# Writing the layer-norm statistics' elementwise output of phase A to a tile of its own, with the waits adjusted

## The chip, the cores and the metric

The kernel runs on the 8 cores of one Trainium2 chip. Each core computes 2 of the 16 sequences on its own; the cores exchange nothing. The metric is the device time of the slowest core, in microseconds (us).

## The reference

For each sequence x of 2048 tokens by 1024 channels:

```python
xn  = layernorm(x)                                   # no scale, no shift, eps 1e-5
q   = xn @ q_w.T + q_b                               # 16 heads of 64
xd  = conv1d(xn, conv_w, stride=2, pad=1) + conv_b   # per channel, 1024 rows left
k,v = xd @ k_w.T + k_b, xd @ v_w.T + v_b
att = softmax(q k^T / 8) v ;  a = att @ out_w.T + out_b
e   = argmax(xn @ W_router)                          # 4 experts
h   = gelu(xn @ W1[e] + b1[e])                       # 4096 wide
f   = layernorm(h @ Wo + bo + xn) * ln_gamma + ln_beta
out = x + a + f
```

## The kernel before

The program is written out by hand. `E.emit(engine, instruction, waits, incs)` appends an instruction to one engine's list; each engine runs its list in the order of emission, and three counting semaphores order the engines against each other: `sT` counts TensorE's steps, `sSC` ScalarE's, `sV` VectorE's. A wait is a pair of semaphore and value, and a wait with value 0 is dropped.

Each core goes through its two sequences, b = 0 and b = 1 (called batch 0 and batch 1 here), one after the other, in three phases, with a barrier of all engines ahead of each:

- **Phase A** (`phaseA`) normalizes x, transposes it to `xnT` (bf16, channels on the partitions) and computes the router's masks. It walks over the 2048 tokens in 8 steps (`kpair`) of two tiles of 128 tokens. The arena is an f32 buffer of 6 x 1024 columns: columns 0 to 2 D and 4 D to 6 D are the two x slots (`xsl`, taken in turn, `par`), columns 2 D to 4 D are `xn`.
- **Phase C** (`phaseC`) makes the depthwise convolution on VectorE (L427 to L442), then the Q, K and V projections on TensorE, whose weights are brought by four loads from GpSimd's queue (`load_w`, L418) into one slot, then attention over four blocks of 512 queries (scores L666, exponentials L675, values L574, reciprocals L587), each block closed by the output projection (L627).
- **Phase B** (`phaseB`) computes all four experts' first layer (L942, GELU L951), selects by mask, the second layer (L1006), and the second layer norm and the sum.

One step of phase A is, in order of emission:

1. SyncE issues the load of 1 MB of x (L272) once the slot is free.
2. ScalarE makes the statistics: for each of the two tiles an Identity (L284) and a Square (L288) over 1024 columns, each with `accum_out`, which adds up the row into `stats`. Only the sums are used. The elementwise output goes to `xn`, where it is overwritten later.
3. VectorE computes mean and variance (L295, L299, L302, L307), ScalarE takes Ln and Exp (L312, L316) for 1/sqrt, VectorE writes the normalized tiles to `xn` (L323, two instructions).
4. For each of the two tiles TensorE does 8 transposes (L338) out of `xn`, ScalarE copies each twice out of PSUM (L345 as bf16 to `xnT`, L348 as f32 to `xnT32`), and TensorE does the router's matmuls on `xnT32` (L358).
5. VectorE copies the logits (L366) and computes the masks of the four experts by 20 small comparisons and products (L374, L378, L381, L386, L391).
6. In batch 0 alone, GpSimd's queue takes 6 "casts" per step (`drain_cast(6)`): a load of a piece of W1 into `castslot` with conversion to bf16 (L235) and a store of it to a scratch tensor in HBM (L239). There are 128 in all, 48 of them emitted in phase A, and the load of the Q weights stands behind these 48 in the queue.

The first statistics instruction of a step carries the waits `w0` (L280 to L283). Since it writes to `xn`, it waits for the transposes and the router of the step before (`m_tr_done`) and for the last mask of the step before (`m_masks_prev`), among others.

`stats` has 16 columns, 8 for each parity of the step. The masks use columns 4 to 7 of their parity as scratch.

Of the kernel before, what the change touches and what calls it, by code (L numbers as in the profile page):

```python
# [7 lines left out]
F32 = mybir.dt.float32  # L8
BF16 = mybir.dt.bfloat16
AF = mybir.ActivationFunctionType  # L10
# [4 lines left out]
D = 1024  # L15
# [73 lines left out]
def build_nc(seq=2048, nb=2, debug=False):  # L89
# [8 lines left out]
    nc = bass.Bass("TRN2", target_bir_lowering=False)  # L98
# [25 lines left out]
    def mksem(name):  # L124
        return Sem(st.enter_context(nc.semaphore(name)), name)
# [5 lines left out]
    sX = [mksem(f"sX{i}") for i in range(2)]  # L131
# [6 lines left out]
    sT = mksem("sT")  # L138
    sSC = mksem("sSC")
    sV = mksem("sV")  # L140
# [30 lines left out]
    mark = {  # L171
        "xnT_free": 0,
        "masksT_free": 0,
        "attn_free": 0,
        "arena_fin": 0,
        "ones_v": 0,
        "A_sc": 0,
        "A_v": 0,
        "wslot": 0,
# [67 lines left out]
    def phaseA(b):  # L247
        barrier(extra=[(sCONST, mark["consts"])])
        ctxA = contextlib.ExitStack()
# [2 lines left out]
        ps_r = ctxA.enter_context(nc.psum_tensor(f"psA_r_{b}", [128, 2 * NE], F32))  # L252
        ps_mt = ctxA.enter_context(nc.psum_tensor(f"psA_mt_{b}", [128, 128], F32))
        xnT32 = ctxA.enter_context(nc.sbuf_tensor(f"xnT32_{b}", [128, CC, 128], F32))
        ptr = [ptr0, ptr1]
        m_masks_prev = 0
        m_router_prev = 0
        m_evac = [0] * (2 * CC)
        NTOT = nb * NT
        xsl = [arena[:, 0:2 * D], arena[:, 4 * D:6 * D]]  # L260
        xn = arena[:, 2 * D:4 * D]
        m_xslot_free = [0, 0]
        m_stats_free = [0, 0]
        m_tr_done = 0
        for kpair in range(NT // 2):
            t0 = 2 * kpair
            g0 = b * NT + t0
            par = kpair % 2
# [6 lines left out]
                waits=[(sV, m_xslot_free[par]), (sV, mark["arena_fin"]),  # L275
                       (sOU[0], sOU[0].n), (sOU[1], sOU[1].n)],
                incs=[(sX[par], 16)])
            mx = sX[par].n
            for a in range(2):
                w0 = ([(sX[par], mx), (sSC, m_stats_free[par]), (sV, m_masks_prev),  # L280
                       (sT, m_tr_done), (sV, mark["arena_fin"] if kpair < 2 else 0),
                       (sT, mark["xnT_free"] if kpair < 2 else 0)]
                      if a == 0 else [(sSC, sSC.n)])  # L283
                E.emit("scalar", lambda s, xb_=xb, a_=a, so_=so: s.activation(  # L284
                    xn[:, a_ * D:(a_ + 1) * D], xb_[:, a_ * D:(a_ + 1) * D], AF.Identity,
                    accum_out=stats[:, so_ + a_:so_ + a_ + 1]),
                    waits=w0, incs=[(sSC, 1)])
                E.emit("scalar", lambda s, xb_=xb, a_=a, so_=so: s.activation(  # L288
                    xn[:, a_ * D:(a_ + 1) * D], xb_[:, a_ * D:(a_ + 1) * D], AF.Square,
                    accum_out=stats[:, so_ + 2 + a_:so_ + 3 + a_]),  # L290
                    waits=[(sSC, sSC.n)], incs=[(sSC, 1)])
            ms0 = sSC.n
# [4 lines left out]
                waits=[(sSC, ms0)], incs=[(sV, 1)])  # L297
# [3 lines left out]
                waits=[(sSC, ms0)], incs=[(sV, 1)])  # L301
# [3 lines left out]
                waits=[(sV, mv4)], incs=[(sV, 1)])  # L305
# [4 lines left out]
                waits=[(sV, mv6)], incs=[(sV, 1)])  # L310
            mv7 = sV.n
            E.emit("scalar", lambda s, so_=so: s.activation(  # L312
                stats[:, so_ + 6:so_ + 8], stats[:, so_ + 4:so_ + 6], AF.Ln, bias=cst[:, 0:1]),
                waits=[(sV, mv7), (sV, m_masks_prev)], incs=[(sSC, 1)])
            ms1 = sSC.n
            E.emit("scalar", lambda s, so_=so, g_=g0: s.activation(  # L316
                murstd[:, NTOT + g_:NTOT + g_ + 2], stats[:, so_ + 6:so_ + 8],
# [1 line left out]
                waits=[(sSC, ms1)], incs=[(sSC, 1)])  # L319
            ms2 = sSC.n  # L320
            m_stats_free[par] = ms2
            for a in range(2):
# [4 lines left out]
                    waits=[(sSC, ms2) if a == 0 else (sV, 0),  # L327
                           (sT, m_tr_done) if a == 0 else (sV, 0)],
                    incs=[(sV, 1)])
# [3 lines left out]
            for a in range(2):  # L333
                t = t0 + a
                for cc in range(CC):
# [5 lines left out]
                        waits=[(sV, m_xn), (sSC, m_evac[ci - 2]),  # L341
                               (sT, mark["xnT_free"] if (kpair == 0 and ci == 0) else 0)],
                        incs=[(sT, 1)])
# [3 lines left out]
                        waits=[(sT, mtr)], incs=[(sSC, 1)])  # L347
                    E.emit("scalar", lambda s, cc_=cc, tp_=tp: s.copy(  # L348
                        xnT32[:, cc_, :], ptr[tp_][:, :]),
                        waits=[(sT, m_router_prev2 or m_router_prev)], incs=[(sSC, 1)])  # L350
                    m_evac[ci] = sSC.n
                for cc in range(CC):
                    ci = a * CC + cc
                    w = [(sSC, m_evac[ci])]
                    if cc == 0:
# [4 lines left out]
                           waits=w, incs=[(sT, 1)] if cc == CC - 1 else ())  # L360
                if a == 0:
# [5 lines left out]
                waits=[(sT, m_router_prev), (sV, m_masks_prev), (sSC, ms2),  # L367
                       (sT, mark["masksT_free"] if kpair == 0 else 0)],
                incs=[(sV, 1)])
            m_lgt = sV.n  # L370
            for e in range(NE):
# [5 lines left out]
                    waits=[(sV, m_lgt), (sV, mprev)])  # L377
# [6 lines left out]
                    incs=[(sV, 1)])  # L384
# [4 lines left out]
                    waits=[(sV, mc)], incs=[(sV, 1)])  # L389
# [4 lines left out]
                    waits=[(sV, mc2)], incs=[(sV, 1)])  # L394
                mprev = sV.n
            m_masks_prev = sV.n
            m_tr_done = sT.n
            if b == 0:
                drain_cast(6)
# [637 lines left out]
    for b in range(nb):  # L1037
        phaseA(b)
        phaseC(b, n_scr_total)
        if b == 0:  # L1040
            cast_ctx.close()
        phaseB(b, n_scr_total)
# [34 lines left out]
```

How the kernel before makes its waits and increments, by code:

```python
    def run(self, eng_name, eng):  # L44
        for fn, waits, incs in self.ops[eng_name]:
            for s, v in waits:
                eng.wait_ge(s.h, v)
            instr = fn(eng) if fn is not None else None
            for s, k in incs:
                instr.then_inc(s.h, k)
```

## Time and profile before

| | us |
|---|---|
| median of the 2 runs shown | 4950.45 |
| the 2 runs | 4911.0 and 4989.9 |
| the profiled execution | 4916.84 |
| its span, first to last instruction, on the slowest core (core 7) | 4915.2 |
| spans of the 8 cores | 4869.0 to 4915.2 |
| TensorE busy on that core | 3784.1 (77%) |
| VectorE busy | 1969.1 (40%) |
| ScalarE busy | 1606.6 (33%) |
| GpSimd busy | 181.5 (4%) |

The page describes one profiled execution on its slowest core. Busy times overlap between engines and are averages over very different phases, so the sum of a change is made from the stretch that it touches. All times of an instruction are counted from the start of the span. "Releaser" is the instruction whose completion ended a wait, as inferred from the semaphores. PEclk is the granted clock of TensorE as a share of 2.4 GHz (1.0 is 2.4 GHz, 0.5 is 1.2 GHz).

### The profile page before, as it was taken

To read this page: it belongs to the slowest core of one execution; us is meant where nothing else is said; L and a number is where in the kernel's file an instruction comes from. 1 tells how busy PE (TensorE), PEld (TensorE's weight loads), DVE (VectorE), ACT (ScalarE), POOL (GpSimd) and SP (SyncE) were. 2 spreads that over 40 slices of the span, in tenths; PEclk is the share of its full clock that TensorE was granted. 3 is DMA by queue.
4 is the path that set the end of the run, shared out by engine and by line. 5 is a ranking of instruction groups with operands and counts; after the bars stand their busy time and mean duration, and the time that the engine had idled before them with its cause. 6 is when DMAs were issued, how large, how long until landed. Compare 5 with 4: busy or idle time off the path is not lost.

```text
span 4915.2 us, 53399 instructions; the slowest of 8 cores (4869.0 to 4915.2 us)
## 1 busy us (share of the span) xinstructions
PE 3784.1 (77%) x15040; PEld 1493.4 (30%) x15040; DVE 1969.1 (40%) x3364; ACT 1606.6 (33%) x2501; POOL 181.5 (4%) x341
## 2 busy tenths in 40 slices
PE   4415899958888878888824679999688888888883
PEld 3302212213333333333313321222233333333331
DVE  1220347733325525435341304676232452552544
ACT  3302246623313313223214324565132231331330
POOL 1111111000000000000000000000000000000000
PEclk9998659979999999999955685899799999999997
DMA  5555544022353443434421120000235345245333
GB/s 115 97 94 92 98 87 86 20 52 103 137 122 140 151 107 133 159 86 161 122 64 37 24 50 3 1 1 1 86 137 150 103 154 146 112 159 126 136 129 73
DMA packets 90176, 473.45 MB, mean 96 GB/s; under 512 B 10976, under 2 KB 11008, under 8 KB 47920
## 3 DMA queue, kind: packets, MB, share of 16 engines
q1 hardware_dynamic: 50464, 318.82, 17.3%
q0 software_dynamic: 39440, 151.22, 17.1%
q8 instruction: 144, 2.36, 0.2%
q14 instruction: 128, 1.05, 0.1%
HBM read 537.15 MB, written 50.33 MB: 120 GB/s over the span
## 4 chain that ended last, share of the span: by engine, by line
PE 60%; DMA 25%; issue 6%; DVE 5%; ACT 3%; SPq 0%; DVEq 0%; POOL 0%; ACTq 0%; POOLq 0%
PE ps L942 29%; DMA w1r<-scrW 10%; DMA castslot<-w 8%; PE psOT L574 7%; PE psS L666 7%; PE ps L1006 6%; DMA wor<-wo 4%; PE psBC L597 3%; PE psOT L627 3%; DMA rowsl<-rows 1%; PE psC L509 1%; PE psC L461 1%; PE psA_r L358 1%; PE psA_tr L338 1%; PE ps L890 1%
## 5 line engine op out<-in xcount | busy, mean ns | idle before, releaser
L942 PE MATMUL ps<-xnT,w1r 128*128 128x512 bf16 x8192 | 1842.2, 384 | 242.7 <-DMA w1r<-scrW 197.2
L942 PEld LDWEIGHTS ps<-xnT,w1r 128*128 128x128 bf16 x8192 | 793.7, 99 | 1288.3 <-issue 395.7
L951 ACT ACTIVATE gbuf<-ps,b_sb 128x512 bf16<-128x512 f32 x1024 | 701.8, 687 | 1359.7 <-PE ps L942 1088.4
L675 ACT ACTIVATE etb<-psS 128x1024 bf16<-128x1024 f32 x512 | 523.4, 1024 | 423.1 <-PE psS L666 405.3
L1006 PE MATMUL ps<-wor,interT 128*128 128x512 bf16 x2048 | 464.7, 388 | 75.9 <-DMA wor<-wo 67.9
L960 DVE TENSOR_TENSOR sel<-gbuf,mbc 128x512 bf16<-128x512 bf16 x256 | 108.8, 425 | 833.2 <-ACT gbuf L951 833.0
L574 PE MATMUL psOT<-etb,v 128*65 128x512 bf16 x1024 | 376.1, 455 | 0.0
L666 PE MATMUL psS<-qT,kT 64*128 64x512 bf16 x1024 | 366.9, 445 | 4.0 <-DVE v L519 2.0
L338 PE MATMUL psA_tr<-eye_f,arena 128*128 128x128 f32 x256 | 97.9, 444 | 328.2 <-DVE arena L323 292.2
L1006 PEld LDWEIGHTS ps<-wor,interT 128*128 128x128 bf16 x2048 | 200.7, 99 | 340.0 <-issue 118.1
L587 DVE RECIPROCAL arena<-psOT 1x512 f32<-1x512 f32 x64 | 214.5, 3352 | 218.8 <-PE psOT L574 217.9
L587 DVE RECIPROCAL rrow<-psOT 1x512 f32<-1x512 f32 x64 | 214.5, 3352 | 118.2 <-PE psOT L574 117.3
L461 PE MATMUL psC<-xnT,wslot 128*128 128x512 bf16 x512 | 116.1, 391 | 136.4 <-DMA wslot<-qwT 136.4
L907 DVE TENSOR_SCALAR diag<-eye_bf,masks_all 128x128 bf16<-128x128 bf16 x128 | 28.7, 251 | 416.0 <-ACT arena L1024 398.7
L1020 ACT COPY arena<-ps 128x1024 f32<-128x1024 f32 x8 | 8.1, 1012 | 535.4 <-PE ps L1006 535.4
L574 PEld LDWEIGHTS psOT<-etb,v 128*65 128x65 bf16 x1024 | 79.1, 119 | 327.6 <-issue 325.0
L519 DVE CAST v<-psC 128x512 bf16<-128x512 f32 x32 | 22.2, 693 | 372.3 <-PE psC L514 372.3
L338 PEld LDWEIGHTS psA_tr<-eye_f,arena 128*128 128x128 f32 x256 | 48.4, 196 | 373.4 <-issue 372.7
L869 POOL DMA_DIRECT2D wor<-wo x64 | 33.8, 528 | 3425.2 <-PE ps L1006 2754.3
L627 PE MATMUL psOT<-wslot,otp 128*128 128x512 bf16 x512 | 131.6, 425 | 24.9 <-DVE otp L606 24.9
L666 PEld LDWEIGHTS psS<-qT,kT 64*128 64x128 bf16 x1024 | 59.0, 97 | 267.4 <-issue 266.9
L984 DVE TENSOR_TENSOR interT<-sel 128x512 bf16<-128x512 bf16 x256 | 108.8, 425 | 41.6 <-DVE sel L980 34.5
(103 smaller groups left out, 2689.7 us busy)
## 6 DMA issues: line engine op xcount, KB each, us to landing
w1r<-scrW SPq DMA_DIRECT2D x256, 1024.0 KB, 7.4
wor<-wo POOLq DMA_DIRECT2D x64, 1024.0 KB, 8.6
castslot<-w POOLq DMA_DIRECT2D x128, 256.0 KB, 5.2
scrW<-castslot POOLq DMA_DIRECT2D x128, 256.0 KB, 3.4
arena<-x SPq DMA_DIRECT2D x16, 1024.0 KB, 6.9
arena<-x SPq DMA_DIRECT2D x32, 512.0 KB, 6.0
out<-arena SPq DMA_DIRECT2D x32, 512.0 KB, 2.9
wslot<-qwT POOLq DMA_DIRECT2D x2, 2048.0 KB, 14.4
```

The source lines that it names most:

```text
L338: E.emit("tensor", lambda t_, cc_=cc, tp_=tp, a_=a: t_.transpose(ptr[tp_][:, :], xn[:, a_ * D + cc_ * 128:a_ * D + (cc_ + 1) * 128], eye_f ...
L461: E.emit("tensor", lambda t_, oc_=oc, tb_=tb, cc_=cc, pp_=pp: t_.matmul(pc[pp_][:, :], wslot[:, cc_ * D + oc_ * 128:cc_ * D + (oc_ + 1) * ...
L574: t_.matmul(ring[r_][0:65, :], v_sb[:, kc_, h_, :], etb_t[:, eo_ + kc_ * 512:eo_ + (kc_ + 1) * 512], start=(kc_ == 0), stop=(kc_ == NKC - 1)),
L587: E.emit("vector", lambda v, r_=pr, sl_=sl: v.reciprocal(rrows[sl_], ring[r_][64:65, :]), waits=[(sT, m_ot[(pqb, ph_)]), (sT, m_bcpar[sl]) ...
L597: E.emit("tensor", lambda t_, sl_=sl: t_.matmul(ps_bc[0:64, :], ones_f[0:1, 0:64], rrows[sl_], start=True, stop=True), waits=[(sV, m_recip ...
L627: E.emit("tensor", lambda t_, oc_=oc, oh_=oh, tt_=tt, r_=rr: t_.matmul(ring[r_][:, :], otp[:, oc_, tt_ * 128:(tt_ + 1) * 128], wslot[:, oc ...
L666: t_.matmul(ps_s[par_][:, j_ * 512:(j_ + 1) * 512], kT[64 * hh2:64 * (hh2 + 1), hp2, (2 * p_ + j_) * 128:(2 * p_ + j_ + 1) * 128], qT[64 * ...
L675: E.emit("scalar", lambda s, par_=spar, pair_=pair, eo=eoff: s.activation(etb_t[:, eo + pair_ * 1024:eo + (pair_ + 1) * 1024], ps_s[par_][ ...
L942: t_.matmul(ps8[:, gp_ * 512:(gp_ + 1) * 512], w1r[:, sl_, cc_ * 512 + ic_ * 128:cc_ * 512 + (ic_ + 1) * 128], xnT[:, cc_, 8 + tb_ * 512:8 ...
L951: E.emit("scalar", lambda s, e_=e, icg_=icg, gp_=gpar: s.activation(gbuf[:, icg_ % 2, e_, :], ps8[:, gp_ * 512:(gp_ + 1) * 512], AF.Gelu, ...
L960: E.emit("vector", lambda v, g2=gp2: v.tensor_tensor(selb[:, 0, :], gbuf[:, g2, 0, :], mbc[:, 0, :], op=ALU.mult), waits=[(sSC, mg), (sV, ...
L1006: t_.matmul(ps8[:, tt_ * 1024 + oh_ * 512:tt_ * 1024 + (oh_ + 1) * 512], interT[:, is2 * 4 + ic_, tt_ * 128:(tt_ + 1) * 128], wor[:, is2 % ...
```

## The change

Phase A gets an f32 tile `dump_t` of 128 x 1024 (4 KB per partition). The four statistics instructions of each step write their elementwise output there and no longer to `xn`. With that, the first of them waits neither for the transposes and router of the step before (`m_tr_done`) nor for the masks of the step before; in the place of the latter it waits for the masks of the last step of the same parity (`m_masks_par[par]`, two steps back), which used the same columns of `stats`. The Ln instruction gets the same substitution. The order of the instructions on each engine stays as it was, and so do the waits of the normalization (L323) for `m_tr_done`.

```diff
+        dump_t = ctxA.enter_context(nc.sbuf_tensor(f"dumpA_{b}", [128, D], F32))
         ptr = [ptr0, ptr1]
         m_masks_prev = 0
+        m_masks_par = [0, 0]
@@ statistics
-                w0 = ([(sX[par], mx), (sSC, m_stats_free[par]), (sV, m_masks_prev),
-                       (sT, m_tr_done), (sV, mark["arena_fin"] if kpair < 2 else 0),
+                w0 = ([(sX[par], mx), (sSC, m_stats_free[par]), (sV, m_masks_par[par]),
+                       (sV, mark["arena_fin"] if kpair < 2 else 0),
                        (sT, mark["xnT_free"] if kpair < 2 else 0)]
                       if a == 0 else [(sSC, sSC.n)])
                 E.emit("scalar", lambda s, xb_=xb, a_=a, so_=so: s.activation(
-                    xn[:, a_ * D:(a_ + 1) * D], xb_[:, a_ * D:(a_ + 1) * D], AF.Identity,
+                    dump_t[:, :], xb_[:, a_ * D:(a_ + 1) * D], AF.Identity,
                     accum_out=stats[:, so_ + a_:so_ + a_ + 1]),
                     waits=w0, incs=[(sSC, 1)])
                 E.emit("scalar", lambda s, xb_=xb, a_=a, so_=so: s.activation(
-                    xn[:, a_ * D:(a_ + 1) * D], xb_[:, a_ * D:(a_ + 1) * D], AF.Square,
+                    dump_t[:, :], xb_[:, a_ * D:(a_ + 1) * D], AF.Square,
                     accum_out=stats[:, so_ + 2 + a_:so_ + 3 + a_]),
                     waits=[(sSC, sSC.n)], incs=[(sSC, 1)])
@@ Ln
-                waits=[(sV, mv7), (sV, m_masks_prev)], incs=[(sSC, 1)])
+                waits=[(sV, mv7), (sV, m_masks_par[par])], incs=[(sSC, 1)])
@@ after the masks
             m_masks_prev = sV.n
+            m_masks_par[par] = sV.n
             m_tr_done = sT.n
```

## Rows read from the trace of the kernel before

**Rows 1.** The page: busy share and granted clock in 40 slices of the span

```profile
PE   4415899958888878888824679999688888888883
PEclk9998659979999999999955685899799999999997
```

**Rows 2.** Waits in 2554.2 to 2776.1 (phase A, batch 1): total us, times, longest

```profile
POOL wslot L418 <- DVE masks_all L391: 317.1, 1, 317.1
DVE lgt L366 <- PE psA_r L358: 123.1, 8, 15.5
ACT arena L284 <- DVE masks_all L391: 50.1, 7, 7.4
ACT arena L284 <- DMA arena<-x: 14.2, 1, 14.2
```

**Rows 3.** Timeline, batch 1, from step 0 into step 1: start, us, instruction, [idle before]

```profile
2574.56 0.27 ACT L348 COPY xnT<-psA_tr 128x128 f32<-128x128 f32 x1
...
2577.77 0.17 DVE L366 COPY lgt<-psA_r 128x8 f32<-128x8 f32 x1 [15.35 <-PE psA_r L358]
...
2581.54 0.16 DVE L391 TENSOR_TENSOR masks_all<-masks_all,stats 128x2 f32<-128x2 f32 x1
2581.96 1.06 ACT L284 ACTIVATE arena<-arena 128x1024 f32<-128x1024 f32 x1 [7.13 <-DVE masks_all L391]
...
2586.64 0.19 ACT L288 ACTIVATION_READ_ACCUMULATOR arena<-arena 128x1 f32 x1
2586.93 0.17 DVE L295 TENSOR_SCALAR murstd<-stats 128x2 f32<-128x2 f32 x1 [5.23 <-ACT arena L288]
...
2590.34 0.68 PE L338 MATMUL psA_tr<-eye_f,arena 128*128 128x128 f32 x2 [12.81 <-DVE arena L323]
```

**Rows 4.** Chain that ended last, batch 1: start, us, what (first step's and last's statistics)

```profile
2554.23 1.16 ACT arena L284 x2
...
2574.30 3.24 PE psA_r L358 x16
...
2747.77 1.16 ACT arena L284 x2
```

**Rows 5.** Timeline: end of phase A in batch 1 and what follows

```profile
2775.24 0.16 DVE L391 TENSOR_TENSOR masks_all<-masks_all,stats 128x2 f32<-128x2 f32 x1
2775.55 0.75 DVE L427 TENSOR_SCALAR arena<-xnT,convw_sb 128x1024 f32<-128x1024 bf16 x1 [0.15 <-DVE masks_all L391]
2776.00 0.53 POOL L418 DMA_DIRECT2D wslot<-qwT  x1 [317.13 <-DVE masks_all L391]
...
2788.51 11.85 PE L461 MATMUL psC<-xnT,wslot 128*128 128x512 bf16 x41 [17.54 <-DMA wslot<-qwT]
```

**Rows 6.** Timeline: end of phase A in batch 0, the casts and Q's weights

```profile
237.34 0.16 DVE L391 TENSOR_TENSOR masks_all<-masks_all,stats 128x2 f32<-128x2 f32 x1
...
334.89 0.55 POOL L239 DMA_DIRECT2D scrW<-castslot  x1 [5.45 <-DMA castslot<-w]
335.50 0.53 POOL L418 DMA_DIRECT2D wslot<-qwT  x1
...
352.19 8.00 PE L461 MATMUL psC<-xnT,wslot 128*128 128x512 bf16 x25 [118.86 <-DMA wslot<-qwT]
```

**Rows 7.** Cast loads (L235) during phase A of batch 0 and after it

```profile
L235 POOL DMA_DIRECT2D castslot<-w x33: 527/527/887, 8.8 to 237.1; - x33
...
L235 POOL DMA_DIRECT2D castslot<-w x15: 527/527/610, 244.5 to 328.9; - x15
```

**Rows 8.** Windows: PE, PEld, DVE, ACT, POOL busy (count), granted clock, DMA share, GB/s

```profile
2559.20:2775.40 216.20, 101.29 (x384) 77.79 (x384) 38.41 (x216) 86.38 (x328) 0.00 (x0) 0.50 0.09 30
18.00:237.50 219.50, 100.94 (x384) 77.73 (x384) 38.42 (x216) 89.78 (x334) 34.71 (x64) 1.00 0.55 106
352.00:357.00 5.00, 4.81 (x12) 1.80 (x13) 0.00 (x0) 0.69 (x1) 1.08 (x2) 1.00 0.41 90
380.00:400.00 20.00, 20.00 (x95) 9.02 (x93) 0.00 (x0) 7.78 (x12) 2.88 (x6) 1.00 0.48 93
2951.00:3100.00 149.00, 149.00 (x278) 23.51 (x276) 73.79 (x46) 63.20 (x62) 0.00 (x0) 0.50 0.00 0
3126.00:3214.00 88.00, 85.50 (x289) 19.00 (x287) 74.60 (x47) 66.39 (x66) 0.00 (x0) 1.00 0.00 1
```

**Rows 9.** Attention of batch 1: its start, and output projections of blocks 0 and 1

```profile
2939.91 1.02 PE L666 MATMUL psS<-qT,kT 64*128 64x512 bf16 x4 [1.01 <-DVE v L519]
...
3109.41 16.78 PE psOT L627 x64
3215.43 16.69 PE psOT L627 x64
```

## The prediction

> **What bounds the kernel now.** I first read the 40 slices of the page [rows 1]: TensorE is near full in most of the span, but in the slices of phase A (the first two of batch 0, slices 21 to 23 of batch 1) it is busy only one to six tenths. The change touches phase A alone, so the rest of the page matters only for what follows from a shift. In the list of waits of batch 1's phase A [rows 2] the reader should see a closed ring: VectorE waits for the router, ScalarE's statistics wait for VectorE's masks seven times, 50.1 us in all, and only the first step waits for x itself. The timeline of one transition [rows 3] shows the ring with its times. The last copy out of PSUM ends at 2574.83; ScalarE then stands idle until 2581.96, because the statistics want to write to `xn` and wait for the masks. The router ends at 2577.54 [rows 4], the masks run from 2577.77 to 2581.70, the statistics from 2581.96 to 2586.83, and then VectorE starts L295 at 2586.93. TensorE gets its next transpose at 2590.34. From step 0 to step 7 the statistics start 193.54 us apart [rows 4], seven periods of 27.65 us.
>
> Then I asked at each end of a phase A what stands between it and TensorE's next work. In batch 1 it is the phase itself: masks end at 2775.40, GpSimd's queue, which had waited 317 us for just that, issues the load of the Q weights at 2776.00, and the first projection starts at 2788.51 [rows 5]. In batch 0 it is not: the masks end at 237.50, but the load of the Q weights stands behind 48 casts in GpSimd's queue, is issued at 335.50, and TensorE starts at 352.19 after 118.86 us of idling [rows 6].
>
> **The change part by part.**
>
> *The same instructions, other target.* Four activations per step write 1024 f32 columns to `dump_t` instead of to `xn`, same shape and type. I take their cost as unchanged, 4.87 us per step with the reads of the accumulators (2586.83 - 2581.96). No row shows a write to another tile of that size at another price; the bound is a whole extra 0 to nothing measurable, and there is cover besides, see below.
>
> *The wait on `m_tr_done` and `m_masks_prev` goes.* In ScalarE's order the statistics of step k+1 stand right behind the last L348 of step k. They would start about 0.05 us after 2574.83, say 2574.9, and end at 2574.9 + 4.87 = 2579.8. That lies beside the router matmuls and the masks. x is no obstacle: its slot was freed a whole step earlier, and only step 0 waits for a load [rows 2]. The replacement wait, for masks two steps back, is long met.
>
> *What does not move.* L295 is behind the masks in VectorE's own list, and the masks end at 2581.70. So the statistics are ready 1.9 us too early to be the bound, and the new start of L295 is set by VectorE's order: 2581.54 + about 0.26, the spacing at which a dependent small instruction follows in these rows (2775.24 to 2775.55 is 0.31), so 2581.8. Before it was 2586.93. Saved: 5.1 us per transition. The 7.1 us of ScalarE's wait are not all gained; 2 us of them are behind the masks, whatever ScalarE does. The stretch from L295 to the end of the masks has the same chain as before (Ln, Exp, L323, 16 transposes with their copies, router, masks): 2559.20 to 2581.70 in step 0. New period: 27.65 - 5.1 = 22.55 us. Had statistics been longer than 6.8 us they would bound; at 4.87 they have 1.9 us of cover, which also is what a slower write to `dump_t` would have to use up first.
>
> *Ln's wait.* It waited for masks that stand ahead of L307 on VectorE and so were already done when L307 was; removing it saves nothing. It costs nothing.
>
> *L323's wait on `m_tr_done` stays* and is met: router done at 2577.54, L323 would start at about 2583.4.
>
> *Batch 1:* 7 transitions x 5.1 = 35.7 us. Step 0 gains nothing; it is released by x and by phase B's end. After the masks the barrier, the load of the Q weights and all later work move earlier together, since each is released by the one before [rows 5].
>
> *Batch 0:* the same 35.7 us are gained inside phase A, which then ends near 202 instead of 237.5, but the load of the Q weights is at the end of the cast queue at 335.50, with 98 us to spare. Cost and gain 0. If that cover were gone (no casts ahead of the weights) the batch would give another 35.7. One side effect has to be bounded: x and the casts share the DMA engines. 33 casts start in the 228.3 us to 237.1, 6.92 us each, and 15 in the 91 us from 244.5 to 335.5, 6.07 us each [rows 7]. So 8 loads of x cost the queue about 33 x 0.85 = 28 us in all. The loads stay 8, only closer together, so I take 0; a tenth of 28, about 3 us either way, is my bound.
>
> *The clock.* TensorE runs batch 1's phase A at a granted 0.50, the 1.2 GHz level [rows 8]. The change takes idle time out (TensorE's gap between steps shrinks from 12.8 to 7.7 us) and leaves the pattern within a step. I take the clock as unchanged. The Trainium skill (page "TensorE: Matmul & The Clock Gate", part 1, "What's actually happening") says that sustained activity releases the throttle, which by itself would favour a faster phase A; part 4 of the page says that transposes do not count as busy in the same way, which would leave it at the lower level. By the second the sum stays, by the first it would be that of the third rival below.
>
> *Sum.* The profiled execution took 4916.84 us (span 4915.2 and 1.6 around it). 4916.8 - 35.7 - 0 = 4881.1 us. The two runs shown are 78.9 us apart and their median of 4950.45 is the middle between them; the profiled execution agrees with the lower one within 6 us, and my sum is for an execution like that. For one like the upper it is 4989.9 - 35.7 = 4954.2.
>
> **The rivals.**
>
> *Both batches gain.* If the Q weights came through in batch 0 as soon as phase A ended, 71.4 us would be saved: 4845. Against it: the queue is in order and 15 casts stand between [rows 6, 7]. Chance 0.04.
>
> *The change does nothing.* If ScalarE still started late (a wait that I have overlooked) or VectorE's masks took the gain back: 4917. For it speaks only that L295 has 1.9 us of slack above it, so the gain is lost only by what delays the statistics by 7 us. Chance 0.04.
>
> *The clock rises in phase A of batch 1.* TensorE's 101.3 us of work [rows 8] would lie in 180.5 us instead of 216.2. If its clock then went to 2.4 GHz, at most half of TensorE's part of the chain would go: per step the two router groups of 3.3 us and about 4.8 us of transposes, 11.4 in all, so 5.7 x 8 = 46 us more: 4835. Batch 0's phase A has a granted clock of 1.00 in the rows and the same busy time of 100.9 us for 384 instructions [rows 8], which would say that the clock changes nothing; but those early rows are doubtful, since under the same 1.00 the first projection does 12 matmuls in 5 us and, some 25 us later, 95 in 20. Chance 0.03.
>
> *Slower: a second attention block at 1.2 GHz.* In both batches the first block of attention runs at 0.50 and the next at 1.00 [rows 8]. Block 0 of batch 1 takes 3109.41 - 2939.91 = 169.5 us to its output projection, block 1 takes 3215.43 - 3126.19 = 89.2: 80.3 us between the levels [rows 9]. The level falls where TensorE, at the start of attention, has short waits for ScalarE, and it comes back with the dense output projection. A shift by 36 us changes where in time each block's start falls. If in batch 1 block 1 also fell, the result would be 4881.1 + 80.3 = 4961, slower than before by 44 us; it decides from the point where the loss exceeds 35.7 us, so from 0.44 of a block. The same with the opposite sign (block 0 stays high) gives 4801. Against both: the order inside phase C is untouched, and block 0 of both batches shows the same level. Chance 0.04 and 0.02.
>
> **How the numbers follow.** The forecast has 0.80: 0.60 for an execution like the profiled one (4881), 0.20 for a value between it and one like the upper of the two runs (up to 4954). The range: downwards I take the forecast with the whole wait of ScalarE gone (50.1 us instead of 35.7, which bounds the step from above), 4867, less 3 us for the casts: 4864. Upwards the shift applied to the upper run, 4954, plus 3: 4957. Below it lie 0.09 (both batches, clock, block 0), above it 0.04; 0.03 is kept for what I have not thought of, so that 0.16 lie outside at most. The likeliest case alone has 4870 to 4892. A measurement of this kernel can tell about 2% from no change, some 98 us. The forecast is 0.7% under the profiled execution. Only the case of a block 0 at the full clock (4801) lies under 4818, and no case reaches 5015; of the unforeseen I put 0.01 under and 0.02 over. So: faster 0.03, within 2% 0.95, slower 0.02.
>
> **What the profile of the changed kernel would show.** In batch 1 the statistics of step 1 start within 0.1 us of the last L348, not 7.1 us later, and the row of ScalarE's waits for masks (50.1 us, 7 times) is gone; statistics starts are 22.5 us apart; L295 follows the last L391 by 0.2 to 0.3 us; VectorE's wait before L295 disappears except in step 0. In batch 0 phase A ends near 202, and the first projection still starts at 352, after some 150 us of idling instead of 119. Phase C starts 36 us earlier in batch 1, with its blocks at 0.50, 1.00, 1.00, 1.00. I am wrong if L295 is found to wait for ScalarE (the statistics were not hidden), if the Q weights of batch 0 are issued earlier or later than 335 by more than 3 us, or if a later stage, phase B above all, takes more time than before.

## The result and the profile after

The ratio of the changed kernel's time to that of the kernel before is 0.9934, with a 95% interval of 0.9912 to 0.9956: faster by 0.66%, some 32 us (22 to 43), which is within 2%. The medians over all executions, 4910.95 us (28) and 4929.23 us (27), contain executions in which the cores of a die ran at a lower clock for part of the time, up to 5461 and 5527 us; this ratio and every time compared below are made from the others.

| | before | after |
|---|---|---|
| profiled execution, us | 4916.84 | 4883.19 |
| span of the slowest core | 4915.2 | 4881.6 |
| spans of the 8 cores | 4869.0 to 4915.2 | 4851.6 to 4881.6 |
| a step of phase A in batch 1 | 27.65 | 22.46 |
| mean of 8 cores: issue of the Q weights in batch 0 | 324.3 | 323.4 |
| mean: from there to the issue of the Q weights in batch 1 | 2424.3 | 2388.8 |
| mean: from there to the core's end | 2143.7 | 2153.0 |

The last three rows cut the span at the two loads of the Q weights, the first thing that each phase C waits for. Nothing moved up to the first (0.9 us), 35.5 us were saved between the two, and the last stretch is 9.3 us longer.

The phase itself shows the saving without scatter: from the first small VectorE instruction of batch 1 to its last mask it is 216.1 to 216.3 us on the eight cores before and 179.8 to 179.9 after, 36.3 us less.

The two longer stretches scatter from one profiled execution to the next. The one between the loads is 2417.2, 2424.5 and 2431.3 us on the mean in three kernels below whose batch 1 does what it did before, and 2382.0, 2387.5, 2396.4 and 2400.2 in four whose batch 1 has the step of the changed kernel, so the 35.5 has some 10 us of scatter on either side. The last one is 2140.4, 2142.8, 2143.2, 2145.7 and 2150.5 us in five of the kernels below that do nothing to it, in no order of how much of the change they carry. Its 9.3 us lie in phase B of batch 1, from its first matmul to the end (1415.0 us before and 1424.0 after on the mean); from the load of the Q weights to that matmul it is 728.7 and 729.1. The kernel with the change in batch 1 alone has 1416.6 in phase B.

The profiled core is another one than before (core 1 and not 7), so starts are compared within a trace and not across the two. The page after, busy share and granted clock in 40 slices:

```profile
PE   4315899958988878888825689996898888888883
PEclk9997659979999999999955775998899999999997
```

Both lines look as in [rows 1], with batch 1's phase A (slices 21 to 23) a little denser and at the same clock. The waits of the kernel after in 2535 to 2722, which is phase A of batch 1 (total us, times, longest), against [rows 2]:

```profile
POOL wslot L421 <- DVE masks_all L393: 281.2, 1, 281.2
PE psA_tr L340 <- DVE arena L325: 141.7, 8, 88.8
DVE lgt L368 <- PE psA_r L360: 123.2, 8, 15.7
ACT dumpA L286 <- DMA arena<-x: 14.3, 1, 14.3
DVE murstd L297 <- ACT dumpA L290: 12.9, 1, 12.9
```

The wait of ScalarE for the masks, 50.1 us in seven pieces, is gone. VectorE waits for the statistics only once, in step 0 (48.8 us in 8 pieces before). The wait for the router is what it was, 123 us: it is now the ring. The timeline of the kernel after from step 0 into step 1 of batch 1 (start, us, instruction, idle before), against [rows 3]:

```profile
2556.13 0.27 ACT L350 COPY xnT<-psA_tr 128x128 f32<-128x128 f32 x1
2556.29 1.07 ACT L286 ACTIVATE dumpA<-arena 128x1024 f32<-128x1024 f32 x1
...
2559.35 0.17 DVE L368 COPY lgt<-psA_r 128x8 f32<-128x8 f32 x1 [15.36 <-PE psA_r L360]
...
2560.99 0.19 ACT L290 ACTIVATION_READ_ACCUMULATOR dumpA<-arena 128x1 f32 x1
...
2563.11 0.16 DVE L393 TENSOR_TENSOR masks_all<-masks_all,stats 128x2 f32<-128x2 f32 x1
2563.22 0.17 DVE L297 TENSOR_SCALAR murstd<-stats 128x2 f32<-128x2 f32 x1
...
2566.57 0.68 PE L340 MATMUL psA_tr<-eye_f,arena 128*128 128x128 f32 x2 [7.47 <-DVE arena L325]
```

The statistics start 0.16 us after the start of the last copy, where ScalarE stood idle for 7.13 us before, and they are over at 2561.18. L297 could have started then and starts at 2563.22, directly behind the last mask instruction. TensorE's gap between steps is 7.47 us instead of 12.81. The row of L297 in batch 1 (min/median/max ns, first and last start) gives the period: (2698.0 - 2540.8) / 7 = 22.46 us.

```profile
L297 DVE TENSOR_SCALAR murstd<-stats x8: 168/169/170, 2540.8 to 2698.0; 128x2 f32<-128x2 f32 x8
```

In batch 0 the masks end at 201.84 on this core, 35.7 us earlier than in [rows 6], and the Q weights are issued at 328.2 all the same:

```profile
L421 POOL DMA_DIRECT2D wslot<-qwT x2: 527/528/530, 328.2 to 2721.3; - x2
...
L235 POOL DMA_DIRECT2D castslot<-w x27: 527/527/535, 9.2 to 197.5; - x27
...
L235 POOL DMA_DIRECT2D castslot<-w x22: 527/527/535, 203.2 to 328.7; - x22
```

27 casts start in the first 194.0 us, 7.19 us each; the remaining 21 of the 48 up to the Q weights take 125.0 us, 5.95 each (one of the 22 in the second row stands behind the Q weights). Counted the same way, from start to start, the kernel before has 7.14 and 6.07 us [rows 7]. The comparison is clearer on the mean of the eight cores, cut where the last load of x has landed: before, 23 casts at 7.12 us each until then and 6.05 afterwards; after, 19 casts at 7.30 and then 6.06. The loads of x stand closer together and slow the queue a little more while they last, and for a shorter time: they cost the 48 casts 25 us before and 23 after, and the casts end where they did.

Windows of the kernel after (PE, PEld, DVE, ACT, POOL busy, granted clock, DMA share, GB/s): attention's block 0 and block 1 of batch 1, and phase A of batch 1, against [rows 8]:

```profile
2900.00:3050.00 150.00, 150.00 (x280) 23.68 (x278) 71.23 (x46) 63.49 (x62) 0.00 (x0) 0.50 0.00 0
3071.00:3158.00 87.00, 84.41 (x285) 18.77 (x284) 74.69 (x47) 65.69 (x65) 0.00 (x0) 0.99 0.00 1
2535.80:2721.00 185.20, 101.21 (x384) 77.75 (x384) 38.21 (x217) 90.26 (x336) 0.00 (x0) 0.50 0.11 38
```

The clock did not change in any of the three.

### The profile page after: what moved, and what is told of

It reads as the page before. It is cut to its first block, busy times and chain, and to the rows that moved or that the text cites. A ratio compares the mean times of both kernels' runs of the same rounds, so it can differ in the third digit from the quotient of the medians.

```text
span 4881.6 us, 53381 instructions; the slowest of 8 cores (4851.6 to 4881.6 us)
## 1 busy us (share of the span) xinstructions
PE 3784.8 (78%) x15040; PEld 1494.8 (31%) x15040; DVE 1968.8 (40%) x3364; ACT 1605.3 (33%) x2501; POOL 181.8 (4%) x341
## 4 chain that ended last, share of the span: by engine, by line
PE 61%; DMA 25%; issue 6%; DVE 5%; ACT 2%; SPq 0%; DVEq 0%; POOL 0%; ACTq 0%; POOLq 0%
PE ps L945 29%; DMA w1r<-scrW 10%; DMA castslot<-w 8%; PE psOT L577 7%; PE psS L669 7%; PE ps L1009 6%; DMA wor<-wo 5%; PE psBC L600 3%; PE psOT L630 3%; DMA rowsl<-rows 1%; PE psC L512 1%; PE psC L464 1%; PE psA_r L360 1%; PE psA_tr L340 1%; PE ps L893 1%
## 5 line engine op out<-in xcount | busy, mean ns | idle before, releaser
L678 ACT ACTIVATE etb<-psS 128x1024 bf16<-128x1024 f32 x512 | 523.3, 1024 | 426.7 <-PE psS L669 408.9
```

What stands on the lines that cost most here:

```text
L678: E.emit("scalar", lambda s, par_=spar, pair_=pair, eo=eoff: s.activation(etb_t[:, eo + pair_ * 1024:eo + (pair_ + 1) * 1024], ps_s[par_][ ...
```

## The experiments

Two theories were to be told apart on three points. The first: the gain is the statistics hidden behind the masks, up to what VectorE's own order leaves; it is made in both batches, and batch 0 loses it ahead of the Q weights. Against it: the gain comes from both batches, or from the target of the write; and the statistics may still lie on the path.

### Where the gain arrives: the change in one batch at a time

```diff
+                new = (b == 0)        # b0_only; (b == 1) in b1_only
+                dst = dump_t[:, :] if new else xn[:, a * D:(a + 1) * D]
-                w0 = ([..., (sV, m_masks_par[par]),
+                w0 = ([..., (sV, m_masks_par[par] if new else m_masks_prev),
+                       (sT, 0 if new else m_tr_done),
```

and the same choice in Ln's wait.

> The change made in batch 0 alone; batch 1 keeps the old target and the old waits. Cover theory (the gain of batch 0 is lost ahead of the Q weights, which stand behind 48 casts): phase A of batch 0 ends near 202 us instead of 237, the load of the Q weights is issued at the same 318 to 335 us on each core as before, and the time is the same within 0.2% (ratio 0.998 to 1.002). Rival (both batches contribute): 35.7 us less, ratio 0.993.

> The change made in batch 1 alone. Cover theory: the whole gain is here, 7 x 5.1 = 35.7 us, ratio 0.993 to before and equal to the full change. Rival (half of the gain comes from each batch): ratio 0.9965.

Measured: in batch 0 alone a ratio of 0.9998 (0.9985 to 1.0010), in batch 1 alone 0.9934 (0.9909 to 0.9959), the same as the full change. With the change in batch 0 alone the step of batch 0 did shrink to (178.6 - 21.3) / 7 = 22.47 us, while that of batch 1 stayed at 27.66, and the Q weights were issued at 312 to 329 us on the eight cores, mean 321.1. The first small VectorE instruction in batch 0 (L301 here), and the loads of the Q weights, in this kernel (min/median/max ns, first and last start):

```profile
L301 DVE TENSOR_SCALAR murstd<-stats x8: 169/169/170, 21.3 to 178.6; 128x2 f32<-128x2 f32 x8
```

```profile
L425 POOL DMA_DIRECT2D wslot<-qwT x2: 527/527/527, 327.7 to 2757.7; - x2
```

So the whole gain is batch 1's, and batch 0's is made and lost. Both expectations of the cover theory hold, and both intervals exclude the rival's ratios (0.993 and 0.9965).

### Taking the cover away: 3 casts per step instead of 6

```diff
             if b == 0:
-                drain_cast(6)
+                drain_cast(3)
```

> The kernel before with 3 casts per step in phase A instead of 6 (24 ahead of the Q weights, the others move behind, ahead of phase B). Cover theory: 24 casts at 6.9 us are through by 175 us, so the Q weights are issued when phase A ends, near 238 us instead of 324 (mean of the cores), some 86 us earlier. All 128 casts must be through before phase B: 104 x 6.9 us after 238 us is 956 us, near the end of attention (about 944 to 956), so 80 to 95 us of this arrive in the time: ratio 0.981 to 0.984. Rival (the casts' total is the bound of batch 0 up to phase B): little gain, under 40 us.

> The changed kernel with 3 casts per step. With the cover gone the change should be worth its gain in both batches: 71 us less than the kernel before with 3 casts per step, where it is worth 35.7 us with 6. Total against before 71 + 86 = 157 us, ratio 0.968, if the casts do not bind ahead of phase B; if they do (104 x 6.9 after 203 us is 921 us, attention would end near 909), 10 to 15 us less of it. Rival (the cover is not what hides the gain of batch 0): the difference of the two stays 36 us.

Measured: 0.9836 (0.9810 to 0.9861) for the kernel before with 3 casts, 0.9691 (0.9656 to 0.9726) for the changed one with 3 casts. The difference between the two is 0.0145 (give or take 0.0043, the two intervals taken together), or 71 us of 4910, give or take 21: with the cover gone the change is worth about twice what it was. The loads of weights in the two traces (min/median/max ns of the issue, first and last start), first before with 3 casts, then changed with 3 casts:

```profile
L418 POOL DMA_DIRECT2D wslot<-qwT x2: 527/528/528, 238.3 to 2678.2; - x2
```

```profile
L421 POOL DMA_DIRECT2D wslot<-qwT x2: 527/528/530, 201.5 to 2621.7; - x2
...
its engine sat idle before it (us, times) until:
  DVE masks_all L393: 303.8, 2
```

Now the queue waits for the masks in both batches ("2" times, where [rows 5] had it once), and the weights are issued at the end of phase A: 238.0 on the mean of the cores, and 201.6 with the change, 36.4 us earlier; in batch 1 the phase is 36.3 us shorter besides. The 86.3 us by which the first is earlier than 324.3 arrive nearly whole in the time (0.0164 of 4910 is 81 us). One detail of the expectation failed without consequence: it had the last cast at 956 us, at the edge of binding; on the profiled core its store was issued at 935.5, before attention's end at about 940, because a cast took 6.7 us and not 6.9. With the change as well the last store is at 873 to 896 us and attention's end at 895 to 903, so the casts did not bind there either.

### Is it the target or the wait?

```diff
-                w0 = ([..., (sV, m_masks_par[par]),
+                w0 = ([..., (sV, m_masks_prev), (sT, m_tr_done),
...
-                waits=[(sV, mv7), (sV, m_masks_par[par])]      # Ln
+                waits=[(sV, mv7), (sV, m_masks_prev)]
```

> The statistics write to the dump tile, but the old waits for router and masks are kept, on the statistics and on Ln. Theory (the wait costs, not the target of the write): the statistics start 7.1 us after the last copy as before, the period is 27.65 us, the time that of the kernel before. Rival (writing to another part of the memory is itself faster or slower beside the transposes): the four statistics instructions take another time than 1.056 us, or the period moves.

The statistics' row in batch 1 of this kernel, and what ended ScalarE's idle time before it:

```profile
L286 ACT ACTIVATE dumpA<-arena x16: 1056/1056/1057, 2555.1 to 2751.1; 128x1024 f32<-128x1024 f32 x16
...
its engine sat idle before it (us, times) until:
  DVE masks_all L393: 50.1, 7
```

1056 ns each, as before, and the 50.1 us of waiting are back to the tenth; the period is 27.66 us. The one execution took 4929.5 us, 19 us above the median of the five of the kernel before that were taken with it (4910.1; the highest is 4913.2), with two cores late at the second phase C (2768 and 2777, the others 2724 to 2752). A single time can't tell that from scatter. The period can, and the mean of the eight cores' spans, 4887.5 us, is not above that of the kernel before (4892.2). The write to another tile is neutral; it only makes the wait unnecessary.

The second half of the change, Ln's wait, was put back alone:

```diff
-                waits=[(sV, mv7), (sV, m_masks_par[par])]
+                waits=[(sV, mv7), (sV, m_masks_prev)]
```

> The changed kernel, but Ln still waits for the masks of the step before. Theory: these masks stand ahead of the small VectorE instructions that Ln waits for anyway, so the wait is always met; the period stays at 22.46 us and the time that of the changed kernel. Rival (Ln's wait is part of the gain): the period grows.

The period is 22.40 us in batch 1 and 22.47 in batch 0, and the one execution took 4886.9 us, against 4909.5, 4916.5 and 4946.5 of the kernel before that were taken with it. Ln's wait was no part of the gain.

### How much slack do the statistics have?

```diff
+            for _ in range(1):        # extra1; range(3) in extra3
+                E.emit("scalar", lambda s, xb_=xb: s.activation(
+                    dump_t[:, :], xb_[:, 0:D], AF.Identity),
+                    waits=[(sSC, sSC.n)], incs=[(sSC, 1)])
             ms0 = sSC.n
```

> The changed kernel with one more activation of 1024 columns behind each step's statistics (it writes to the dump tile and is used for nothing). Order theory (the start of the next step's small VectorE instructions is set by the masks ahead of them in VectorE's list, and the statistics have 1.9 us of slack): the added 1.0 to 1.2 us are hidden, the period of a step stays at 22.5 us. Rival (the statistics are still on the path): the period grows by the 1.0 to 1.2 us to 23.6 us.

> The same with three more activations, 3.1 to 3.5 us. Order theory: only what exceeds the slack of 1.9 us shows, so the period is 23.7 to 24.1 us. Rival (on the path): 25.6 to 26.0 us. Rival (something later than the masks sets the period): 22.5 us.

The row of the first small VectorE instruction (L301 here) in batch 1, first with one extra activation, then with three, there with what it waited for:

```profile
L301 DVE TENSOR_SCALAR murstd<-stats x8: 168/169/170, 2546.7 to 2704.1; 128x2 f32<-128x2 f32 x8
```

```profile
L301 DVE TENSOR_SCALAR murstd<-stats x8: 169/169/170, 2559.1 to 2725.6; 128x2 f32<-128x2 f32 x8
its engine sat idle before it (us, times) until:
  ACT dumpA L295: 25.6, 8
```

One extra: (2704.1 - 2546.7) / 7 = 22.49 us, the period of the changed kernel. Three: 166.5 / 7 = 23.79, which is 1.33 us more, and VectorE now waits for ScalarE in every step. In the transition looked at closely, the three take 3.35 us and the wait is the excess over the slack:

```profile
2579.28 3.35 ACT L295 ACTIVATE dumpA<-arena 128x1024 f32<-128x1024 f32 x3
...
2581.13 0.16 DVE L397 TENSOR_TENSOR masks_all<-masks_all,stats 128x2 f32<-128x2 f32 x1
2582.74 0.17 DVE L301 TENSOR_SCALAR murstd<-stats 128x2 f32<-128x2 f32 x1 [1.44 <-ACT dumpA L295]
```

3.35 - 1.9 = 1.45, beside the 1.44 of the wait and the 1.33 by which the period grew. The slack of 1.9 us that the prediction had read out of the trace of before is confirmed from both sides, to about 0.1 us, and with it that VectorE's order, not ScalarE, sets the new period. One execution of each kernel counts, 4871.1 us with one extra activation and 4888.8 with three; single times can't tell a difference of 9 us (7 x 1.33) from scatter, so the case rests on the periods.

### A version beyond both

If the order on VectorE is what is left, it can be changed. In the next kernel the small instructions and the normalization of step k+1 are emitted ahead of the masks of step k; the statistics of the first tile of step k+1 go between the copies of the two tiles of step k, where ScalarE is idle for 3.1 us during the router's matmuls. The pieces of a step are those of the changed kernel (one more wait for x stands ahead of the second tile's statistics), emitted from another place:

```diff
+        a_load(0); a_stat(0, 0); a_stat(0, 1); a_norm(0)
         for kpair in range(NT // 2):
...
                 if a == 0:
                     m_router_prev2 = sT.n
+                    if kpair + 1 < NT // 2:
+                        a_load(kpair + 1)
+                        a_stat(kpair + 1, 0)
             m_router_prev = sT.n
+            m_tr_done = sT.n
+            if kpair + 1 < NT // 2:
+                a_stat(kpair + 1, 1)
+                a_norm(kpair + 1)
             mo = NE * g0              # masks of step k follow
```

> What the theory says a version beyond both would be. On top of the change: the small VectorE instructions and the normalization of step k+1 are put ahead of the masks of step k in VectorE's list, the statistics of the first tile of step k+1 are put between the copies of the two tiles of step k, where ScalarE is idle for 3.1 us while TensorE does the router, and 3 casts per step instead of 6. Theory: period 22.5 - 1.9 (slack, now ahead of the masks) - 2.5 (one tile's statistics in the gap) = 18.0 us, so batch 1 saves 67 us against before; in batch 0 the Q weights are issued at 171 to 176 us (24 casts at 6.9 us or the end of phase A), 149 us earlier than the mean of before, of which up to 15 may be lost to the casts ahead of phase B. Sum 200 to 216 us, ratio 0.956 to 0.959. Rival (masks now hold up the next step's router): period 20 us or more, ratio over 0.963.

> The reordered step (period 18.17 us measured in the version with 3 casts per step) with 6 casts per step as before. Cover theory: the gain of batch 0 is lost ahead of the Q weights, the 9.49 x 7 = 66 us of batch 1 arrive: ratio 0.9865. Rival (the shorter phase A of batch 0 frees the DMA engines for the casts): the Q weights are issued more than 10 us earlier than before (mean 324 us) and the ratio is under 0.984.

With 3 casts per step the ratio is 0.9582 (0.9561 to 0.9603), that is 205 us less than before and the best version of the study. The first small VectorE instruction of batch 1 in this kernel:

```profile
L309 DVE TENSOR_SCALAR murstd<-stats x8: 169/170/171, 2394.3 to 2521.5; 128x2 f32<-128x2 f32 x8
```

(2521.5 - 2394.3) / 7 = 18.17 us, where 18.0 was expected. The Q weights of batch 0 are issued at 173 to 188 us (mean 179.5), 144.8 us earlier than before; there the casts bind again, since phase A is over at 170 to 171. They did not bind ahead of phase B: their last store is issued at 854 to 875 us, and attention ends at 872 to 887. With 6 casts per step the period is the same, 18.16 us, and the weights are issued at 321.2 us on the mean, 3.1 earlier than before. Two executions of it took 4851.2 and 4858.8 us, against 4909.5, 4916.5 and 4946.5 of the kernel before that were taken with it: 61 us less by the medians and 69 by the means, where 66 were expected; there are too few for an interval. In the trace the stretch between the two loads of the Q weights is 2359.1 us on the mean, 65.2 less than before. The rival in which the casts profit from the shorter phase is out by the issue of the weights, which came 3 us earlier and not 10.

## Why the prediction was right

The forecast of 4881.1 us stands beside 4883.2 of the profiled execution after, made against 4916.8 before: 35.7 us less were forecast, 33.7 came. As a ratio it is 0.9927 against 0.9934, inside the interval. That the two profiled executions agree with the sum to 2 us is luck in part: the mean of the eight cores' spans fell by 27.0 us only, since phase B of batch 1 happened to be 9 us longer, and the interval itself is 22 us wide. The mechanism does not rest on that agreement but on the step and on the length of the phase.

- **Per transition 5.1 us.** Measured 27.65 - 22.46 = 5.19. The new start of L295 had been put 0.26 us after the start of the last mask instruction, as if it depended on it. It follows 0.11 us after (2563.11, 2563.22), since it does not. 7 x 5.19 = 36.3, which is what the phase of batch 1 lost on every core.
- **Two of the 7.1 us stay behind the masks.** Right, and shown by the extra activations. Who counts ScalarE's wait of 50.1 us as the gain gets 50 instead of 36: the wait was removed, but only as much of it is gained as the next thing in VectorE's queue allows.
- **Batch 0 gives nothing.** Right, shown by the change in one batch at a time and by the version with 3 casts. The side effect on the casts, bounded at 3 us, was 0.9 on the mean of the cores. The bound was a tenth of 28 us that had been miscounted: from 8.8 to the next start at 244.5 the 33 casts take 7.14 us each and not 6.92, which would give 35 us; counted only while loads of x last it is 25 [rows 7]. Nothing in the forecast hung on it.
- **Two signs of being wrong appeared by their letter.** The Q weights of batch 0 are issued at 328.2 us on the core profiled after, 7 us before the 335 of the prediction. But 335.5 was the latest of the eight cores, which spread over 312 to 336 before and 318 to 328 after; the mean moved by 0.9 us, and the first projection from 340.0 to 339.7. A bound of 3 us on one core was narrower than that spread. And phase B of batch 1 took 9 us longer in this execution. With the change in batch 1 alone it took 1.7 us longer than before, with a ratio equal to that of the full change, so it is taken as scatter; what makes phase B scatter was not looked into.
- **Target and Ln's wait cost nothing.** Right, each by its own kernel.
- **The clock stays.** Right: 0.50 in phase A of batch 1, and 0.50 and 0.99 in the first two attention blocks. The rise of the clock and the second slow block did not occur in the profiled execution after; why the first block of both batches runs at 1.2 GHz was not looked into, and is worth 80 us per batch by [rows 9].
- **The upper part of the range** was not needed. It had been drawn from the upper one of two runs of the kernel before (4989.9 us) and not from anything that the change does.

## What to carry to other kernels

A removed wait is seldom worth its whole length. The freed work ends earlier, but the instruction that uses its result also stands behind other work in the list of its own engine, and the gain stops there: here 5.2 of 7.1 us per step. So lay the freed work along the timeline and see behind whom it ends up. Then look for what stands between the shortened phase and the next one that needs it. Here the same edit is worth 0 in one batch and 36 us in the other, because a queue of unrelated transfers sat in front of one load; moving 24 of these transfers behind the load was worth about twice the edit itself (81 us against 36) and made the edit count double. When a scratch output is written only because the instruction must have one, a tile of its own (4 KB per partition here) takes a false dependence out of a ring, that is, a wait that exists only because an output which nobody reads was put where live data lie.

## What the runs showed of the hardware

Little that was not expected. ScalarE's activations of 1024 f32 columns had a median of 1.056 to 1.057 us whether the target was `xn` or the dump tile, and whether TensorE was idle or did the router's matmuls beside them (single ones took up to 1.081 us). The 48 casts of phase A took 315.2 us before and 314.3 after on the mean of the eight cores, though the last of the 8 loads of x was issued at 163 us before and at 137 after: a cast took 7.12 and 7.30 us while loads of x lasted and 6.05 and 6.06 afterwards, so that the larger slowdown and its shorter duration made up for each other. Block 0 of attention took 168 to 170 us in both batches on all eight cores, before and after, at a granted clock of 0.51 to 0.52, and block 1 took 89 us at 0.98 to 0.99.
